# Values stationary in the last attention layer of a two-layer transformer kernel, its sums from a product with ones, and a router written in fewer instructions

## The chip, the cores and the metric

The kernel runs on all eight cores of one Trainium2 chip. Each core works on two of the sixteen batch elements (called batch 0 and batch 1 below) and never talks to another core. The time of a run is that of its slowest core, in device microseconds. Below, the engines have the names of the profile: PE is the matrix engine, PEld its weight loads, DVE the vector engine, ACT the scalar engine, POOL is GpSimd, SP issues most transfers.

## The reference

Two layers, each adding an attention and a feed-forward result to its input. Layer 0 has causal attention with 16 heads of 64 and, beside it, attention routed to two of four experts per token. Layer 1 is where most of the change lies: causal attention whose scores are clamped with a tanh, and a feed-forward with a sine in it.

```
    def _L1_attn_ref(x, Wq, Wk, Wv, Wo):
...
        sim = jnp.einsum('bhid,bhjd->bhij', q, k) * SCALE
        sim = SOFTCLAMP * jnp.tanh(sim / SOFTCLAMP)
        causal = jnp.tril(jnp.ones((n, n), dtype=bool))
        sim = jnp.where(causal, sim, jnp.finfo(sim.dtype).min)
        attn = jax.nn.softmax(sim, axis=-1)
        out = jnp.einsum('bhij,bhjd->bhid', attn, v)
        out = out.transpose(0, 2, 1, 3).reshape(b, n, H * DH)
        return jnp.einsum('bnf,df->bnd', out, Wo)
...
        logits = x @ router_w + router_b
        probs = jax.nn.softmax(logits, axis=-1)
        _, top2 = jax.lax.top_k(probs, 2)
...
    xn = _layernorm(x, axis=-1)
    x = x + _L0_attn_ref(xn, ...) + _L0_ffn_ref(xn, ...)
    xn = _layernorm(x, axis=-1)
    x = x + _L1_attn_ref(xn, ...) + _L1_ffn_ref(xn, ...)
```

A sequence has 256 tokens (two blocks of 128) and a width of 128. The 16 heads go in 8 pairs, since two heads of 64 fill 128 partitions.

## The kernel before

All work stands in one table, `ORDER`, a list of 265 steps such as `1:Co:3`: the batch element, the kind of step, its number. Every engine runs through the whole table in this order and does its own part of each step, waiting on semaphores where it needs another engine's part. So the table sets the order of each engine's queue, and a step that is late on one engine holds everything behind it on that engine.

The kinds that matter here, with their lines. Layer 0: `Na`, `N0`, `T0` are the layer norm and the transpose of the input; `RL` computes the router's logits (PE, then `DVE` L1073 to L1077); `RO` is the routing itself, `route()` at L1019 to L1051, all on DVE, one for each batch element, each instruction waiting for the one before it through `link`; its outcome (`chosen`, `barred`, `shares`) is turned by PE in `RQ`, `RK` (L515) and `RW` (L520). `W:...` splits a weight into a high and a low part: ACT makes the high part (L755), and DVE (L1059) or POOL (L921) subtracts it from the raw one. `Aq`, `Ak`, `Av` are the projections, `As` the scores, `Ae` exponentials on ACT and their scaling on POOL, `At` the transposes of the probabilities (PE L574), `Ao` their product with the values (L584: values stationary, 64 columns for each head). `Av` is taken out of PSUM by DVE (L1103), with its bias. `Fp`, `Fv`, `Fm`, `Fs`, `Fn`, `Fo` are the routed attention; `Fo` sums and multiplies (L687) and DVE takes a reciprocal of 512 columns for it (L1183). `X1` (L696, L701, L705) is the output product of layer 0 and the norm of layer 1.

Layer 1, for each batch element: `T1`; `Cp` (projection of queries and keys of a pair), `Cv` (values, taken out of PSUM by ACT, L825), `Cs` (scores with keys on the partitions, PE L597; ACT takes tanh and exp, L843 and L846; POOL masks two diagonal blocks with one instruction, L937), `Co` (the product with the values), `Ct`, and `Hp`, `Hs`, `Hr` (the feed-forward). In `Co` the probabilities are stationary and the values move. A value block holds 64 columns of a head and one column of ones, and a window of 128 columns is streamed, so that the sum of the probabilities comes out as column 64:

```
607:    oo = o[:, (2 * qb + e) * WIDE:(2 * qb + e + 1) * WIDE]
609:    mm = pe.matmul(oo, pp[:, qb, e, :], v_window(j, 0, 2 * p + e), start=True, stop=(qb == 0))
611:        mm = pe.matmul(oo, pp[:, 2, e, :], v_window(j, 1, 2 * p + e), start=False, stop=True)
```

The result has queries on the partitions. DVE takes the reciprocal of 4 sums (L1143) and scales two blocks of 128 columns (L1145) into `an`; `Ct` lets PE transpose two pairs (L619), and ACT writes them to `at` (L830). `X2` and `X3` (L721, L726, L734) are the output products; `X3` of both elements ends the program.

PSUM is split in two rings. Projections, `At`, `Ao`, `Fo`, `Co`, `Ct` and `Hp` take turns in four banks (`PROJ`): a step may start only when the step four turns before has been taken out. Scores (`As`, `Fm`, `Fs`, `Cs`, `X1`, `X2`) take turns in two double banks. Probabilities of the causal heads have three buffers (`NPA`).

## Time and profile before

| | us |
|---|---|
| median of the three runs shown | 257.44 |
| lowest and highest | 255.9, 257.68 |
| the profiled execution, slowest core | 257.19 |
| its span (first to last instruction), core 2 | 255.3 |
| spans of the eight cores | 247.3 to 255.3 |

The profile shows one core, the slowest, which is core 2. The span leaves out 1.9 us of the execution's time. DVE was busy for 179.4 us, ACT for 148.8 and POOL for 90.5. A matmul of float32 operands stands in the trace as two records; a transpose, or a matmul of the split (fp32r) parts, as one. Busy times of PE overlap a little where matmuls are pipelined, so a step's cost is better read as the distance from its first record to the next step's.

### The profile page before, as it was taken

The numbers are of one execution on the slowest core, as the hardware profiler recorded it, in microseconds if no ns is written. First come the engines' busy times: TensorE is split into PE (matmuls) and PEld (weight loads), VectorE is DVE, ScalarE is ACT, GpSimd is POOL, SyncE is SP. The second block draws the span as 40 slices with busy tenths as digits, with TensorE's granted clock in tenths as the row PEclk, the third lists the DMA queues.
The fourth block names the chain that finished last, engine by engine and source line by source line (L and its number), as shares of the span: only waits on it lengthen the run. The fifth ranks groups of instructions, "written<-read, shape, count | busy, mean of one in ns | idle before, by whom it ended". The sixth has DMA issues, their size and how long they took to land.

```text
span 255.3 us, 5541 instructions; the slowest of 8 cores (247.3 to 255.3 us)
## 1 busy us (share of the span) xinstructions
PE 233.5 (91%) x1962; PEld 166.9 (65%) x1962; DVE 179.4 (70%) x449; ACT 148.8 (58%) x322; POOL 90.5 (35%) x138
## 2 busy tenths in 40 slices
PE   0868999999958999999999999999999999979995
PEld 0646776765345774645595756747465997979995
DVE  6797598799997599585865798685926287783121
ACT  2353858777760895965548753636272177996500
POOL 4460759062490318736065413403040430121100
PEclk9995699999995999999999999999999999999999
DMA  6990000200000000000500000000000120000001
GB/s 127 254 320 26 3 1 0 85 1 4 0 3 0 1 3 1 3 0 3 167 0 1 3 0 3 0 4 0 3 0 3 35 89 3 0 3 0 5 0 41
DMA packets 5194, 7.60 MB, mean 30 GB/s; under 512 B 672, under 2 KB 3888, under 8 KB 5168
## 3 DMA queue, kind: packets, MB, share of 16 engines
q1 hardware_dynamic: 4864, 7.21, 9.5%
q8 instruction: 16, 0.26, 0.4%
q10 hardware_dynamic: 304, 0.04, 0.1%
q14 instruction: 10, 0.08, 0.1%
HBM read 6.99 MB, written 0.26 MB: 28 GB/s over the span
## 4 chain that ended last, share of the span: by engine, by line
PE 75%; DVE 15%; issue 4%; ACT 3%; DMA 2%; POOL 0%; SPq 0%; DVEq 0%; ACTq 0%
PE ps L475 13%; PE ps L687 10%; PE ps L663 6%; PE ps L563 5%; PE ps L584 5%; PE ps L609 5%; PE ps L574 4%; PE ps L597 4%; PE ps L696 3%; PE ps L647 3%; DVE chosen L1043 2%; PE ps L539 2%; PE ps L611 2%; PE ps L726 2%; PE ps L705 2%
## 5 line engine op out<-in xcount | busy, mean ns | idle before, releaser
L876 ACT ACTIVATE probs_f<-ps 128x1024 f32<-128x1024 f32 x32 | 31.0, 1022 | 24.4 <-PE ps L666 24.4
L1175 DVE TENSOR_REDUCE chosen<-ps 128x4 fp32r<-128x1024 f32 x32 | 37.7, 1221 | 6.9 <-PE ps L654 6.7
L931 POOL TENSOR_SCALAR probs_a<-probs_a,over_q 128x128 f32<-128x128 f32 x64 | 27.2, 445 | 36.4 <-DVE over_q L1124 36.4
L802 ACT ACTIVATE probs_a<-probs_a,nmax_q 128x128 f32<-128x128 f32 x64 | 28.2, 446 | 3.8 <-DVE nmax_q L1117 3.8
L1183 DVE RECIPROCAL of<-ps 128x512 f32<-128x512 f32 x8 | 26.8, 3347 | 2.0 <-PE ps L687 2.0
L937 POOL TENSOR_SCALAR_AFFINE_SELECT probs_a<-probs_a 128x512 f32<-128x512 f32 x16 | 10.5, 654 | 42.7 <-ACT probs_a L846 42.7
L962 POOL TENSOR_TENSOR of<-of,w_bc 128x512 f32<-128x512 f32 x8 | 10.6, 1320 | 39.5 <-DVE of L1186 39.5
L843 ACT ACTIVATE probs_a<-ps 128x768 f32<-128x768 f32 x16 | 12.9, 809 | 17.1 <-PE ps L597 17.0
L1117 DVE CUSTOM_DVE_ANT_0 probs_a<-ps,later 128x128 f32<-128x128 f32 x64 | 18.7, 353 | 3.8 <-PE ps L563 3.8
L609 PE MATMUL ps<-v,probs_a 128*128 128x128 f32 x128 | 20.2, 280 | 0.0
L663 PE MATMUL ps<-qs,kf 32*128 32x512 f32 x128 | 18.2, 638 | 1.4 <-issue 1.3
L574 PE MATMUL ps<-ident,probs_a 128*128 128x128 f32 x96 | 14.8, 293 | 3.9 <-DVE kf L1158 3.9
L609 PEld LDWEIGHTS ps<-v,probs_a 128*128 128x128 f32 x128 | 16.8, 191 | 1.7 <-issue 1.1
L574 PEld LDWEIGHTS ps<-ident,probs_a 128*128 128x128 f32 x96 | 11.2, 148 | 7.3 <-DVE kf L1158 4.1
L687 PE MATMUL ps<-probs_f,ones 128*32 128x512 f32 x128 | 15.4, 598 | 0.0
L563 PE MATMUL ps<-qk 64*128 64x128 f32 (+1 forms) x128 | 15.2, 374 | 0.1
L687 PE MATMUL ps<-probs_f,vf 128*32 128x512 f32 x128 | 15.2, 592 | 0.0
L949 POOL TENSOR_TENSOR qs_r<-qf,sel_bc 128x512 fp32r<-128x512 f32 x8 | 10.2, 1273 | 13.6 <-ACT qf L856 13.6
L1143 DVE RECIPROCAL ra<-ps 128x4 f32<-128x4 f32 x16 | 2.9, 181 | 16.8 <-PE ps L611 16.7
L584 PE MATMUL ps<-by_key,v 128*64 128x256 f32 (+1 forms) x128 | 14.2, 349 | 0.4 <-DVE by_key L1133 0.4
L1097 DVE COPY qk<-ps 128x512 f32<-128x512 f32 x16 | 10.6, 686 | 4.7 <-PE ps L475 4.6
L846 ACT ACTIVATE probs_a<-probs_a 128x768 f32<-128x768 f32 x16 | 13.5, 845 | 0.5
(189 smaller groups left out, 575.4 us busy)
## 6 DMA issues: line engine op xcount, KB each, us to landing
...
```

The lines of the kernel that those rows point to most:

```text
L475: mm = pe.matmul(o, a, b, start=(n == 0), stop=(n == 2))
L563: mm = pe.matmul(o[:, e, a:a + b], q[r, a:a + P], k[r, 0:b], start=True, stop=True)
L574: mm = pe.transpose(proj(j, r)[:, c], pp[:, e, c], ident)
L584: mm = pe.matmul(o[DH * e:DH * (e + 1), kb * P:SEQ], v[:, j, kb, 2 * p + e, 0:DH], kt[:, e, 0:2 * P] if kb == 0 else kt[:, e, 2 * P:3 * P] ...
L609: mm = pe.matmul(oo, pp[:, qb, e, :], v_window(j, 0, 2 * p + e), start=True, stop=(qb == 0))
L663: pe.matmul(bank[h], kf[tile[h], j, buf, c], qs[tile[h], j, buf, :], start=True, stop=False)
L687: mm = pe.matmul(proj(j, r)[HROWS * h:HROWS * (h + 1), :], lhs, probs_f[:, h, kb * SLOTS:(kb + 1) * SLOTS], start=(kb == 0), stop=(kb == 1))
L802: ins = nc.scalar.activation(pp[:, e, c], pp[:, e, c], ACT.Exp, scale=-1.0, bias=nmax_q[:, b, e, qb:qb + 1], accum_out=sums_q[:, b, e, qb: ...
L876: nc.scalar.activation(probs_f[:, 2 * n:2 * n + 2, s[2] * SLOTS:(s[2] + 1) * SLOTS], scores(j, r), ACT.Exp, scale=ROUTED_SCALE).then_inc(f ...
L931: ins = nc.gpsimd.tensor_scalar(pp[:, e, c], pp[:, e, c], over_q[:, b, e, qb:qb + 1], 1.0, ALU.mult, ALU.mult)
L1175: nc.vector.tensor_reduce(top[:, 2 * n:2 * n + 2, :, EXPERTS:AUX].rearrange("p h c o -> p h (c o)"), scores(j, r).rearrange("p a (b c) -> ...
L1183: nc.vector.reciprocal(of[:], proj(j, sums)).then_inc(freed(j, sums), 1)
```

## The change

Layer 1: `Co` is turned round. The values are stationary (64 columns for each head), the probabilities move, as `Ao` does it in layer 0; the result has the head's columns on the partitions, so it needs no transpose. `Ct` and its ACT copy are gone, the tile `an` too. The sums now come from a product with a 128 by 64 tile of ones, so that each of the 64 partitions of a head gets them. POOL adds the two key blocks of the second query block after its mask (a new tensor_tensor of 256 columns, `fold1_done`); the product with ones reads, for each head, the first query block's probabilities and this sum. DVE takes the reciprocal of 256 columns (not of 4) and multiplies 256 columns in one instruction straight into `at`. The layout of `probs_a` is by head now.

Router: `route()` handles both token blocks and all four copies of the rows in one instruction each, and makes `shares` in one step; 26 instructions become 13. POOL now waits at `RO` until the routing is done.

Loads and layer 0: the value bias of layer 0 is added as a column when `Ao` is taken out (the probabilities sum to one), and no longer as rows when `Av` is; so 768 KB of bias rows become 256 KB. Weights come in as separate, contiguous arrays for each chunk. Two of four `Av` blocks of each element are taken out by ACT. `l1_v` is loaded early, without a wait on SP. The columns of ones and the zero tails in `v` are gone, with five memsets.

`ORDER` is another list throughout, with 8 steps fewer. For example its first lines:

```diff
-0:Na 1:Na 0:N0 0:BQ 0:W:rt 1:N0 0:T0 0:W:l0_qk0 1:T0 0:W:l0_v 0:RL 0:RO 0:Aq:0 0:Ak:0 0:W:ffn_qk 0:K 0:Aq:1 0:W:ffn_v
+0:K 0:Na 1:Na 0:N0 1:N0 0:W:rt 0:T0 0:BQ 0:W:l0_qk0 1:T0 0:RL 0:RO 0:W:ffn_qk 0:Aq:0 0:Ak:0 0:Ak:1 0:W:l0_v 0:Aq:1
...
+V_BY_SCALAR = (1, 3)
...
-                    pe.wait_ge(set_up, SET_UP + 1)
                     pp = probs_a[:, PROBS.bank(j, ("Cs", p)), :, :, :]
+                    for kb in range(BLKS):
+                        for e in range(2):
+                            pe.matmul(o[DH * e:DH * (e + 1), kb * P:SEQ], v[:, j, kb, 2 * p + e, :],
+                                      pp[:, e, 0:BLKS, :] if kb == 0 else pp[:, e, BLKS, :], start=(kb == 0), stop=(kb == 1))
+
+                    pe.wait_ge(fold1_done, MASKED[j, ("Cs", p)])
                     for e in range(2):
-                        for qb in range(BLKS):
-                            oo = o[:, (2 * qb + e) * WIDE:(2 * qb + e + 1) * WIDE]
-                            mm = pe.matmul(oo, pp[:, qb, e, :], v_window(j, 0, 2 * p + e), start=True, stop=(qb == 0))
-                            if qb:
-                                mm = pe.matmul(oo, pp[:, 2, e, :], v_window(j, 1, 2 * p + e), start=False, stop=True)
-                    mm.then_inc(done, 1)
-                elif kind == "Ct":
...
+                        mm = pe.matmul(o[DH * e:DH * (e + 1), SEQ:2 * SEQ], ones[:], pp[:, e, 0:BLKS + 2:BLKS + 1, :],
+                                       start=True, stop=True)
...
-                    nc.scalar.activation(at[:, j, s[1], :], proj(j, s)[:, 0:SEQ], ACT.Copy).then_inc(freed(j, s), 1)
-                elif kind == "Cv":
+                    nc.scalar.activation(at[:, j, s[1], :], proj(j, s)[:, 0:SEQ], ACT.Identity, bias=column("v0", s[1])
+                                         ).then_inc(freed(j, s), 1)
+                elif kind in ("Av", "Cv") and (kind == "Cv" or s[1] in V_BY_SCALAR):
...
+                elif kind == "RO":
+
+                    pool.wait_ge(routes_ready, ROUTED[j, ("RL",)])
...
+                    pool.wait_ge(mask_done, MASKED[j, s])
+                    nc.gpsimd.tensor_tensor(pp[:, :, BLKS + 1, :], pp[:, :, 1, :], pp[:, :, BLKS, :], ALU.add
+                                            ).then_inc(fold1_done, 1)
...
+                ranks = rank[:].rearrange("p b (o e) -> p b o e", o=1).to_broadcast([P, BLKS, GH, EXPERTS])
                 for c in range(2):
-                    mine = slice(c * BLKS, (c + 1) * BLKS)
-                    for h in range(GH):
-                        r = slice(HROWS * h, HROWS * h + EXPERTS)
-                        nc.vector.tensor_scalar(chosen[:, j, mine, r], rank[:], float(c), -1.0, ALU.is_equal, ALU.mult)
-                    ins = nc.vector.tensor_scalar(shares[:, :, c, :], rank[:], float(c), None, ALU.is_equal)
-                link(ins)
-                for h in range(GH):
-                    r = slice(HROWS * h, HROWS * h + EXPERTS)
-                    nc.vector.tensor_scalar(barred[:, j, :, r], rank[:], 1.5, FAR, ALU.is_gt, ALU.mult)
+                    to = chosen[:, j, c * BLKS:(c + 1) * BLKS, :].rearrange("p b (h r) -> p b h r", h=GH)[:, :, :, 0:EXPERTS]
+                    nc.vector.tensor_scalar(to, ranks, float(c), -1.0, ALU.is_equal, ALU.mult)
...
-                    p = s[1]
-                    if p >= 2:
-                        full(dve, j, ("Ct", (p - 2) // 2))
-                    o = proj(j, s).rearrange("p (n c) -> p n c", c=WIDE)
                     if (j, s) in OUTPUT_BEFORE:
                         read(dve, *OUTPUT_BEFORE[j, s])
-                    link(nc.vector.reciprocal(ra[:].rearrange("p (n o) -> p n o", o=1), o[:, :, DH:DHV]))
-                    for b in range(BLKS):
-                        ins = nc.vector.tensor_tensor(
-                            an[:, j, p % 2, b, :].rearrange("p (e d) -> p e d", e=2), o[:, 2 * b:2 * b + 2, 0:DH],
-                            ra[:, 2 * b:2 * b + 2].rearrange("p (e o) -> p e o", o=1).to_broadcast([P, 2, DH]),
-                            ALU.mult)
-                    ins.then_inc(freed(j, s), 1)
+                    link(nc.vector.reciprocal(ra[:], proj(j, s)[:, SEQ:2 * SEQ]))
+                    nc.vector.tensor_tensor(at[:, j, s[1], :], proj(j, s)[:, 0:SEQ], ra[:], ALU.mult).then_inc(freed(j, s), 1)
```

How this stands in the engines' queues, at three places. First, PE at the end of the program, around the output product of batch 0 (`probs_a` are the probabilities, `an` the scaled result, `y` and `at` operands of the output product). Before:

```order
L619 MATMUL ps<-ident,an 128x128 x4
L721 MATMUL ps<-y,probs_f 128x128 x8
L726 MATMUL ps<-y,at 128x128 x12
L609 MATMUL ps<-v,probs_a 128x128 x2
L611 MATMUL ps<-v,probs_a 128x128
```

The same place of the changed kernel (its line numbers are its own; L593 and L598 are `Co`):

```order
L593 MATMUL ps<-probs_a,v 64x256 x2
L593 MATMUL ps<-probs_a,v 64x128 x2
L598 MATMUL ps<-probs_a,ones 64x256 x2
L701 MATMUL ps<-y,probs_f 128x128 x8
L706 MATMUL ps<-y,at 128x128 x12
```

A pair has six matmuls in both; the four transposes for each two pairs are gone.

Second, DVE in the middle of layer 0, where batch 1 is routed. Before, the last rows ahead of the routing and its first five (eleven more rows of it follow, down to L1050, and then `kf` L1158):

```order
L1089 TENSOR_SCALAR qk<-ps,col 128x512
L1175 TENSOR_REDUCE chosen<-ps 128x2x2 x2
L1124 RECIPROCAL over_q<-sums_q 128x4
L1059 TENSOR_TENSOR w_l_lo<-y,w_l_hi 128x1024
L1183 RECIPROCAL of<-ps 128x512
L1186 TENSOR_TENSOR of<-ps,of 128x512
L1124 RECIPROCAL over_q<-sums_q 128x4
L1022 TENSOR_REDUCE r<-ex 128x2
L1023 RECIPROCAL r<-r 128x2
L1024 TENSOR_TENSOR pr<-ex,r 128x8
L1028 TENSOR_TENSOR less<-pr 128x16
L1029 TENSOR_TENSOR same<-pr 128x16
```

The changed kernel, the whole routing of batch 1 and the row ahead of it:

```order
L1077 COPY v<-ps 128x512 x2
L1003 TENSOR_REDUCE r<-ex 128x2
L1004 RECIPROCAL r<-r 128x2
L1005 TENSOR_TENSOR pr<-ex,r 128x8
L1008 TENSOR_TENSOR less<-pr 128x32
L1009 TENSOR_TENSOR same<-pr 128x32
L1012 TENSOR_TENSOR same<-same,tie 128x32
L1013 TENSOR_TENSOR less<-less,same 128x32
L1014 TENSOR_REDUCE rank<-less 128x8
L1021 TENSOR_SCALAR chosen<-rank 128x8x4 x2
L1023 TENSOR_SCALAR max_r<-rank 128x8x4
L1025 SCALAR_TENSOR_TENSOR shares<-rank,pr 128x2x4 x2
```

It now stands behind two value blocks and well ahead of the first 512-column reciprocal; before, it stood right behind that one.

Third, DVE in layer 1 of batch 1, behind the sine's products (`probs_f` with `amp`). Before, one pair is a reciprocal of 4 and two products:

```order
L1222 SCALAR_TENSOR_TENSOR probs_f<-probs_f,amp 128x256 x8
L1143 RECIPROCAL ra<-ps 128x4
L1145 TENSOR_TENSOR an<-ps,ra 128x128 x2
L1143 RECIPROCAL ra<-ps 128x4
L1145 TENSOR_TENSOR an<-ps,ra 128x128 x2
L1097 COPY qk<-ps 128x512 x2
```

The changed kernel:

```order
L1186 SCALAR_TENSOR_TENSOR probs_f<-probs_f,amp 128x256 x8
L1073 COPY qk<-ps 128x512
L1112 RECIPROCAL ra<-ps 128x256
L1113 TENSOR_TENSOR at<-ps,ra 128x256
L1112 RECIPROCAL ra<-ps 128x256
L1113 TENSOR_TENSOR at<-ps,ra 128x256
```

Six pairs in a row stand there now, with no copy between them.

## Rows read from the trace of the kernel before

**Rows 1.** The page: busy time, share of the span, instructions of PE.
```profile
PE 233.5 (91%) x1962; PEld 166.9 (65%) x1962; DVE 179.4 (70%) x449; ACT 148.8 (58%) x322; POOL 90.5 (35%) x138
```

**Rows 2.** Spans and granted clock of two of the cores.
```profile
core 0: 247.3 us, clock 0.993
...
core 2: 255.3 us, clock 0.966
```

**Rows 3.** What PE waited for, behind the first input: total, times, longest.
```profile
PE ps L574 <- DVE kf L1158: 3.9, 1, 3.9
PE ps L515 <- DVE shares L1050: 2.7, 1, 2.7
PE ps L619 <- DVE an L1145: 1.4, 1, 1.4
```

**Rows 4.** Stages of core 2: length, busy time (instructions) by engine, granted clock.
```profile
20.00:30.00 10.00, 10.00 (x34) 7.09 (x35) 7.02 (x33) 6.32 (x22) 2.88 (x4) 0.52 0.02 6
70.00:85.00 15.00, 11.12 (x80) 7.87 (x74) 12.03 (x41) 5.99 (x13) 6.14 (x8) 0.77 0.01 2
```

**Rows 5.** The same stages of core 0.
```profile
20.00:30.00 10.00, 10.00 (x84) 7.61 (x83) 9.16 (x24) 7.80 (x26) 7.01 (x11) 1.00 0.02 4
70.00:85.00 15.00, 13.90 (x116) 10.42 (x117) 12.03 (x48) 9.64 (x33) 3.25 (x8) 0.89 0.01 2
```

**Rows 6.** PE's timeline late in layer 1: start, length, line, records.
```profile
232.91 1.03 PE L619 MATMUL ps<-ident,an 128*128 128x128 f32 x8
233.78 0.61 PE L609 MATMUL ps<-v,probs_a 128*128 128x128 f32 x4
...
235.12 0.61 PE L609 MATMUL ps<-v,probs_a 128*128 128x128 f32 x4
```

**Rows 7.** From the chain that ended last: start, length, line.
```profile
107.47 3.59 PE ps L687 x32
...
119.19 0.80 PE ps L584 x8
```

**Rows 8.** DVE by line and shape: count, busy, mean ns.
```profile
L1183 DVE RECIPROCAL of<-ps 128x512 f32<-128x512 f32 x8 | 26.8, 3347 | 2.0 <-PE ps L687 2.0
...
L1145 DVE TENSOR_TENSOR an<-ps,ra 128x128 f32<-128x128 f32 x32 | 7.8, 286 | 0.6
...
L1143 DVE RECIPROCAL ra<-ps 128x4 f32<-128x4 f32 x16 | 2.9, 181 | 16.8 <-PE ps L611 16.7
...
L1068 DVE TENSOR_TENSOR xt_lo<-ps,xt_hi 128x256 fp32r<-128x256 f32 x4 | 1.7, 421 | 1.8 <-ACT xt_hi L764 1.8
```

**Rows 9.** POOL by line and shape.
```profile
L937 POOL TENSOR_SCALAR_AFFINE_SELECT probs_a<-probs_a 128x512 f32<-128x512 f32 x16 | 10.5, 654 | 42.7 <-ACT probs_a L846 42.7
...
L964 POOL TENSOR_TENSOR y<-of 128x256 f32<-128x256 f32 x8 | 6.3, 788 | 0.6
```

**Rows 10.** Timeline of DVE and POOL while batch 0 is routed.
```profile
10.21 2.38 POOL L921 TENSOR_TENSOR w_l_lo<-probs_f,w_l_hi 128x1024 fp32r<-128x1024 f32 x1 [3.19 <-ACT w_l_hi L755]
...
10.48 2.13 DVE L1077 TENSOR_TENSOR lg<-lg,r 128x8 f32<-128x8 f32 x1
...
14.99 2.58 DVE L1043 TENSOR_SCALAR chosen<-rank 128x8 fp32r<-128x8 f32 x4
...
19.55 0.23 DVE L1050 TENSOR_TENSOR shares<-shares,pr 128x8 f32<-128x8 f32 x2
```

**Rows 11.** DVE's timeline while batch 1 is routed.
```profile
70.08 0.13 DVE L1022 TENSOR_REDUCE r<-ex 128x2 f32<-128x8 f32 x1
...
77.18 0.24 DVE L1050 TENSOR_TENSOR shares<-shares,pr 128x8 f32<-128x8 f32 x2
```

**Rows 12.** Longer stages of core 2, columns as in group 4.
```profile
30.00:120.00 90.00, 85.07 (x747) 54.39 (x746) 74.49 (x195) 61.35 (x169) 44.85 (x74) 0.96 0.02 7
...
150.00:202.00 52.00, 50.74 (x476) 32.30 (x475) 33.45 (x42) 22.31 (x29) 13.62 (x15) 1.00 0.01 1
202.00:253.00 51.00, 49.06 (x419) 45.69 (x418) 27.11 (x80) 31.51 (x46) 8.05 (x12) 1.00 0.05 17
```

More of the change, by code:

```diff
@@ L442, in _ @@
                 load(name, dst, src)
+            load_chunk("l1_v")
             for j, s in PROGRAM:
-                if s == ("W", "l1_v"):
-                    for i in range(BATCH):
-                        for n in range(4):
-                            read(sp, i, ("Av", n))
-                    load_chunk("l1_v")
-                elif s == ("LV",):
+                if s == ("LV",):
                     for key in last_of([(0, ("Ao", p)) for p in range(PAIRS)]):
@@ L722, in run @@
                                       stop=False)
-                    made(j, *[("Ct", m) for m in range(PAIRS // 2 - 1)])
+                    made(j, *[("Co", m) for m in range(PAIRS - 2)])
                     for m in range(PAIRS - 2):
@@ L754, in run @@
                             full(act, i, product)
-                    nc.scalar.activation(part(W[w][0]), raw, ACT.Copy).then_inc(w_hi, 1)
+                    hi = part(W[w][0])
+                    nc.scalar.activation(hi, like(raw, hi), ACT.Copy).then_inc(w_hi, 1)
                 elif kind == "K":
@@ L959, in run @@
                         for i in range(BATCH):
-                            for value in [("Av", n) for n in range(4)] + [("Fv", 0), ("Fv", 1)]:
-                                read(pool, i, value)
+                            for b in range(BLKS):
+                                read(pool, i, ("Fv", b))
                     nc.gpsimd.tensor_tensor(of[:], of[:], w_bc[:, j, :], ALU.mult).then_inc(weighed, 1)
@@ L1024, in route @@
                 link(nc.vector.tensor_tensor(pr[:], ex[:], over_experts(r2[:]), ALU.mult))
-                for b in range(BLKS):
-                    mine = pr[:, b, :].rearrange("p (e o) -> p e o", o=1).to_broadcast([P, EXPERTS, EXPERTS])
-                    other = pr[:, b, :].rearrange("p (o e) -> p o e", o=1).to_broadcast([P, EXPERTS, EXPERTS])
-                    nc.vector.tensor_tensor(less[:, b, :, :], mine, other, ALU.is_lt)
-                    ins = nc.vector.tensor_tensor(same[:, b, :, :], mine, other, ALU.is_equal)
-                link(ins)
+                mine = pr[:].rearrange("p b (e o) -> p b e o", o=1).to_broadcast([P, BLKS, EXPERTS, EXPERTS])
+                other = pr[:].rearrange("p b (o e) -> p b o e", o=1).to_broadcast([P, BLKS, EXPERTS, EXPERTS])
+                nc.vector.tensor_tensor(less[:], mine, other, ALU.is_lt)
+                link(nc.vector.tensor_tensor(same[:], mine, other, ALU.is_equal))
                 less_, same_ = (a[:].rearrange("p b e o -> p (b e o)") for a in (less, same))
@@ L1097, in run @@
                     nc.vector.tensor_copy(qk[:, QK1.bank(j, s), :], proj(j, s)).then_inc(freed(j, s), 1)
-                elif kind == "Av":
+                elif kind == "Av" and s[1] not in V_BY_SCALAR:
                     b, half = s[1] // 2, s[1] % 2
                     full(dve, j, s)
-                    dve.wait_ge(loaded["bias_v"], 16)
-                    bias = b_v0[:, 512 * half:512 * (half + 1)]
-                    nc.vector.tensor_tensor(v[:, j, b, 8 * half:8 * half + 8, 0:DH],
-                                            *(a.rearrange("p (h d) -> p h d", h=8) for a in (proj(j, s), bias)),
-                                            ALU.add).then_inc(freed(j, s), 1)
+                    nc.vector.tensor_copy(v[:, j, b, 8 * half:8 * half + 8, :], proj(j, s).rearrange("p (h d) -> p h d", h=8)
+                                          ).then_inc(freed(j, s), 1)
                 elif kind == "As":
```

159 lines of the change are left out of this document (71 added, 88 removed).

## The prediction

> **What bounds the kernel now.** Read the page's busy shares first: PE is busy for 91% of the span, no other engine for more than 70% [rows 1]. So the time is PE's work plus the places where PE stands still or runs slowly, and the list of PE's waits names those behind the first input: one wait of 3.9 us in the middle of layer 0, one of 2.7 us for the first routing, one of 1.4 us for `an` in layer 1 [rows 3]. Then compare the cores. They run the same program, yet core 0 ends after 247.3 us and core 2 after 255.3 [rows 2]. The stages show why: from 20 to 30 us both have PE busy throughout, but core 0 gets through 84 instructions at a granted clock of 1.00 and core 2 through 34 at 0.52, which is the lower of the two levels, 1.2 instead of 2.4 GHz [rows 4, 5]. This stretch follows the 2.7 us wait; the second such stretch (0.77 on core 2, 0.89 on core 0) holds and follows the wait of 3.9 us. Before both, PE had been standing. A wait thus costs its own length on every core and, on those where the clock falls, some time at half speed behind it, and the slowest core is one where that happened twice. From 150 us on the granted clock is 1.00 and PE is busy for 50.7 of 52 and 49.1 of 51 us [rows 12].
>
> **The change, part by part.** The sum is made against the profiled execution, 257.2 us with a span of 255.3 on core 2; that is 0.2 us below the median of the runs shown, so the result may be read as a median.
>
> *No `Ct`.* Eight records (two `Ct`) take from 232.91 to 233.78, so one takes 0.44 us [rows 6]; eight of them are 3.5 us of PE, all on the engine that bounds. ACT loses eight copies, which were hidden.
>
> *`Co` turned round.* Before, a pair is 12 records of 128 columns; one pair starts at 233.78 and the next at 235.12, 1.34 us later [rows 6]. Now the eight records of the product have the shape of `Ao`, 0.80 us [rows 7]. The product with ones (64 columns stationary, 256 moving, two heads) has no row. Nearest is `Fo`: 32 records of 512 columns onto four column groups take 3.59 us [rows 7]; if four run side by side that is 8 turns of 0.45 us for 512 columns, 0.22 for 256. Two heads side by side, two records each, give two turns, 0.45 us. If they did not run side by side it would be four turns, 0.9. I take 0.47, since `Ao` with the same two column groups does overlap: by the same turns its 0.80 would be 0.67 overlapped and 1.34 not. So a pair costs 1.27 us; 16 pairs gain 1.1 us, and at the other end (0.9) lose 5.8. Both ends stay for the range.
>
> *The fold on POOL.* Mask 0.65 us, then an addition of 256 columns, 0.79 us [rows 9]. It is needed only for the second half of `Co`, 0.8 us after the first has started, so it is covered wherever PE reaches `Co` at mask time or later. POOL was busy 8 of 51 us in the last stage [rows 12] and gets 9 us for its 12 folds there: nothing queues. Without that cover it would cost up to 0.8 us in a pair. I take 0.3 twice, where two `Cs` follow ACT's sine and table loads closely.
>
> *DVE in layer 1.* This is the dear part. A reciprocal of 512 columns takes 3.35 us, one of 4 takes 0.18 [rows 8]; 256 columns are between, and near proportional to 512: 1.67 us. With the product of 256 columns (0.42) a pair needs 2.09 us of DVE, where it needed 0.18 + 2 x 0.29 = 0.75. Sixteen pairs add 21 us. In the table 12 pairs, of both elements, lie after `X1` of batch 1, where 11 lay before. DVE's 27.1 us of that stage become 27.1 - 8.3 + 25.1 + 0.7 (one more copy) = 44.6 of about 51 [rows 12], 87%. In the stage before it, DVE goes from 33.5 to about 38 of 52. So DVE does not become the bound in the sum, but PE will wait for a PSUM bank where the four of the ring are all held by steps that DVE has yet to take out. I followed the queues from `1:X1` on, each step with its duration: such waits come at `1:Cv:3` (0.6), `1:Cv:0` (0.5), `1:Cp:2` (0.7), and at `1:Cs:7`, whose copy stands on DVE behind the sine's products (about 0.6), with 0.6 for the folds and some small ones: 3.4 us, where the stage has 1.4 now [rows 3]. Cost 2.0 us net. The end itself is covered: the last pair's 2.1 us on DVE lie beside `1:X2` on PE.
>
> A rule of the Trainium skill bears on this price. "VectorE: DVE Perf Modes", section "First, the fixed hardware budget", says that the reciprocal is an iterative divide with a repeat count of 8. Eight cycles at that page's 0.96 GHz would be an estimate of 2.13 us for 256 columns, and 5.5 us more of DVE in the last stage. The trace's row of 512 columns disagrees (6.5 ns a column, not 8.3), and the sum goes by the row.
>
> *The first routing.* DVE's tiny instructions stretch under POOL: L1077 works on 8 columns and takes 2.13 us, and ends when POOL's subtraction ends (12.6); one of four L1043 does the same (2.58 us for four) [rows 10]. The skill states this as a lock: "SBUF — State Buffer", section "Who interferes with whom", says that DVE and GpSimd share a port pair, and whoever comes second is blocked for the whole instruction. Here the trace agrees, and the new wait of POOL at `RO` is aimed at it. Of the routing's 19.8 - 10.5 = 9.3 us about 4.5 are such blocks; of the rest, 26 instructions become 13 of about 0.19. So `routes_ready` comes near 13.6 instead of 19.8. Meanwhile PE has four projections and the logits of batch 1, until some 15 us: the wait of 2.7 us is gone, and with it the half-speed stretch. On core 2 a clock of 0.52 over 10 us means 10 x 2 x 0.48 = 9.6 us at the lower level, where half is lost: 4.8 are given back [rows 4]. Together 7.5; on core 0, which kept 1.00 [rows 5], only the wait. What is late next is POOL's `w_ffn_lo` (2.4 us from 13.7 on, wanted at about 17): covered by 1 us. The bound below is nothing, if PE then stands for something else there.
>
> *The second routing.* It runs from 70.1 to 77.4, 7.3 us [rows 11], behind a 3.35 us reciprocal, and PE stands 3.9 us for what DVE has behind it [rows 3]. With 13 instructions and POOL waiting it takes about 2.5, and it stands elsewhere, ahead of the first `Fo`. I count the wait of 3.9 as gone, and the half-speed stretch: 15 x 2 x 0.23 = 6.9 us at half speed [rows 4], 3.4 back. Together 7.3.
>
> *Small parts.* Four of eight `Av` go from DVE to ACT: each is about 0.7 us off DVE, which was busy for 74.5 of 90 us there, and hidden on ACT, which was for 61.4 [rows 12]. The loads were ahead of their uses but for the first ones, which are unchanged. Five memsets are 0.3 us ahead of the first input's arrival: nothing. `0:K` now heads ACT's queue, and waits for the last of three small loads; the input's chain through DVE gives it 2 us. The new order of layer 0 moves nearly every step, with no row for what it brings; I allow 2.5 us for new small waits, from nothing to 8.
>
> The sum: 257.2 - 3.5 - 1.1 - 7.5 - 7.3 + 2.0 + 2.5 = 242.3. The other way, from core 0, which lost little to the clock: 247.3 + 1.9 = 249.2; less 4.6 for PE's work, some 2 for its wait in the first routing (core 2 has 2.7), 3.9 and 1.7 (15 x 0.11) in the second; plus 4.5: 241.5. The two meet, as they should: without the stretches all cores are alike. I take 242.
>
> **Rivals.** *The middle wait stays.* The routing moves, but `Fo`'s reciprocal of 3.35 us still stands ahead of what PE wants from DVE, and PE stands 3 to 4 us with its slow stretch behind it somewhere else. For it: DVE's 74.5 of 90 us [rows 12], in an order that can't be left. Against: the routing of 7.3 us was twice as long as the reciprocal. Time 242 + 6 = 248. Chance 0.18.
>
> *DVE bounds layer 1.* If the reciprocal of 256 costs 2.1, or my hand-followed waits are too kind, the last 50 us grow by 5: 247. For it: 87% busy in order, and each pair on PE (2.0 with its `Cs`) is shorter than on DVE (2.1). Against: projections and output products lie between. Chance 0.13.
>
> *Both*, or the product with ones not overlapped as well: 253. Chance 0.08.
>
> *Slower.* One mechanism: every pair's 2.1 us on DVE stands on the path, because PE's next step needs the bank or buffer that the pair holds. 242 + 16 x 2.1 = 276. It decides from (257.2 - 242) / 16, about 1 us a pair, on. Against: ring of four banks, three buffers. Chance 0.07.
>
> *The gains are not what they seem*: half-speed stretches of together 10 us and more come on some core elsewhere, behind other waits, as they did on core 2 behind two of them, and the time ends within 1%: 0.05.
>
> **How the numbers follow.** Likeliest (236 to 246): 0.49. Rivals with 247 to 253: 0.39 as above. About 1% is what a measurement of this kernel can tell from no change. Faster by over 1% (below 254.9): 0.49 + 0.18 + 0.13 + 0.07 of the 0.08 = 0.87; within 1%: 0.05 + 0.01 = 0.06; slower: 0.07. The range 236 to 251 holds the likeliest and the first two rivals, 0.80.
>
> **What would show it.** The wait of PE at the turned `chosen` (L515 before) is under 1 us and the granted clock stays at 1.00 from 20 us on, on every core; the spans of the cores lie within 3 us of each other. The routing takes under 3 us on DVE. No wait of over 2 us stands in the middle. The reciprocal of 256 columns reads near 1670 ns, a pair on PE near 1.27 us. DVE is busy for 43 to 46 us of the last 50, and PE's waits there sum to about 3.5. The prediction is wrong if PE's list of waits shows several of 1 us for `at` or `qk` in layer 1, or if the clock falls again behind some wait.

## The result, and the profile after

| | before | after |
|---|---|---|
| time, median (us) | 257.17 (255.9 to 257.68, 4 runs) | 243.17 (242.84 to 244.11, 4 runs) |
| profiled execution (us) | 257.2 | 243.06 |
| its slowest core's span | 255.3 (core 2) | 241.3 (core 1) |

The ratio is 0.948, 95% interval 0.943 to 0.953: 14.0 us less, where 15.2 (to 242.0) had been predicted, and inside the range. Some executions of any of these kernels are disturbed (the cores of a die show a lower granted clock and the time is longer), so every time below is of the others; in the profiled execution of the kernel before it is cores 4 to 7 that are longer by this measure, and the rows are of cores 0 and 2. The page of the kernel after, busy time by engine, against [rows 1]:

```profile
PE 223.8 (93%) x1930; PEld 151.7 (63%) x1930; DVE 193.2 (80%) x399; ACT 146.8 (61%) x318; POOL 101.2 (42%) x153
```

PE has 9.7 us less of it and DVE 13.8 us more. Three of the cores (span, granted clock), against [rows 2]:

```profile
core 0: 238.7 us, clock 1.000
core 1: 241.3 us, clock 0.986
core 2: 241.1 us, clock 0.986
```

The spread of 8 us over the eight cores has become 2.6. What PE waited for on core 1, behind the first input (total, times, longest), against [rows 3]:

```profile
PE ps L583 <- DVE qk L1073: 2.3, 1, 2.3
...
PE ps L512 <- ACT one_r L751: 0.7, 1, 0.7
...
PE ps L461 <- DVE at L1113: 0.5, 1, 0.5
PE ps L593 <- POOL probs_a L915: 0.5, 2, 0.3
```

The wait of 2.7 us for the first routing is gone and that of 3.9 us for `kf` is at most 0.2. A new one of 2.3 us has come, for a copy of `qk` in layer 1. The early stages of core 2, columns as in [rows 4]:

```profile
20.00:30.00 10.00, 10.00 (x75) 7.46 (x74) 7.61 (x20) 8.41 (x27) 9.45 (x13) 0.83 0.01 2
70.00:85.00 15.00, 14.57 (x149) 8.61 (x147) 13.95 (x26) 11.06 (x34) 10.82 (x16) 1.00 0.00 1
```

75 and 149 records of PE stand where [rows 4] had 34 and 80. In the first stage the granted clock is 0.83, so part of it ran at the lower level of 1.2 GHz. Ahead of it PE waits 1.4 us on this core for `one_r`, ACT's copy of what `RQ` made; cores 4 and 7 show the same (1.3 and 1.4 us; 0.83 and 0.85). The first routing on DVE's timeline, core 0 (start, length):

```profile
9.69 0.17 DVE L1049 TENSOR_TENSOR lg<-ps,col 128x8 f32<-128x8 f32 x1 [0.55 <-PE ps L461]
...
10.92 0.17 DVE L1005 TENSOR_TENSOR pr<-ex,r 128x8 f32<-128x8 f32 x1
...
12.12 0.27 DVE L1021 TENSOR_SCALAR chosen<-rank 128x32 fp32r<-128x32 f32 x2
...
12.38 0.24 DVE L1025 SCALAR_TENSOR_TENSOR shares<-rank,pr 128x8 f32<-128x8 f32 x2
```

It takes 2.9 us, from 9.69 to 12.62, and no instruction is stretched. The 9.3 us of [rows 10] are counted from the third instruction on (`lg<-lg,r`); from there it is 2.5 us here, and from the first instruction the kernel before took 9.7. DVE by line and shape (count, busy, mean ns), against [rows 8], and PE's product and ones of the turned `Co`:

```profile
L593 PE MATMUL ps<-probs_a,v 128*64 128x256 f32 (+1 forms) x128 | 14.5, 348 | 0.5 <-POOL probs_a L915 0.5
...
L598 PE MATMUL ps<-probs_a,ones 128*64 128x256 f32 x64 | 10.2, 398 | 0.0
```

```profile
L1112 DVE RECIPROCAL ra<-ps 128x256 f32<-128x256 f32 x16 | 28.0, 1753 | 3.6 <-PE ps L598 2.8
L1147 DVE RECIPROCAL of<-ps 128x512 f32<-128x512 f32 x8 | 26.8, 3344 | 2.5 <-PE ps L667 2.5
...
L1113 DVE TENSOR_TENSOR at<-ps,ra 128x256 f32<-128x256 f32 x16 | 6.8, 425 | 0.5
...
L1186 DVE SCALAR_TENSOR_TENSOR probs_f<-probs_f,amp 128x256 f32<-128x256 f32 x8 | 5.5, 758 | 0.0
```

The reciprocal takes 1753 ns (1670 were predicted) and one pair follows the next on DVE at 2.3 us (2.09 predicted).

**Where the time now goes.** The last stage of layer 1, core 1 and then core 0 (columns as above):

```profile
208.00:216.00 8.00, 7.50 (x72) 5.23 (x70) 7.72 (x12) 6.17 (x8) 2.66 (x4) 1.00 0.01 2
216.00:224.00 8.00, 5.70 (x39) 3.48 (x35) 7.83 (x11) 5.33 (x7) 3.46 (x6) 0.72 0.00 1
224.00:232.00 8.00, 8.00 (x66) 7.11 (x64) 5.61 (x6) 0.00 (x0) 0.95 (x2) 0.85 0.01 2
```

```profile
216.00:224.00 8.00, 5.69 (x54) 4.38 (x51) 7.83 (x11) 5.20 (x6) 3.46 (x6) 1.00 0.00 1
224.00:232.00 8.00, 7.80 (x72) 6.67 (x71) 7.48 (x8) 0.00 (x0) 0.82 (x2) 1.00 0.01 2
```

DVE has hardly a gap from 208 to 224 us: it is busy for 7.7 and 7.8 of 8 us. PE stands for 2.3 us in the second row, on every core. Core 0 keeps its clock behind that and ends at 238.7; core 1 drops to the lower level (1.2 GHz) for part of these 16 us and ends at 241.3. From 216 to 224 us six of the eight cores show a clock between 0.72 and 0.85, and cores 0 and 6 show 1.00. The timeline of core 0 shows the wait itself:

```profile
213.62 5.53 DVE L1186 SCALAR_TENSOR_TENSOR probs_f<-probs_f,amp 128x256 f32<-128x256 f32 x8
...
216.66 0.92 PE L583 MATMUL ps<-qk 64*128 64x256 f32 x8
...
219.07 0.68 DVE L1073 COPY qk<-ps 128x512 f32<-128x512 f32 x1
...
219.89 0.92 PE L583 MATMUL ps<-qk 64*128 64x256 f32 x8 [2.31 <-DVE qk L1073]
```

The copy of `1:Cp:7` is queued behind the eight products of `0:Hs`, and PE's `1:Cs:7` needs it.

### The profile page after: what moved, and what is told of

It is laid out like the page before. It is cut to its first block, busy times and chain, and to the rows that moved or that the text cites. A ratio compares the mean times of both kernels' runs of the same rounds, so it can differ in the third digit from the quotient of the medians.

```text
span 241.3 us, 5396 instructions; the slowest of 8 cores (238.7 to 241.3 us)
## 1 busy us (share of the span) xinstructions
PE 223.8 (93%) x1930; PEld 151.7 (63%) x1930; DVE 193.2 (80%) x399; ACT 146.8 (61%) x318; POOL 101.2 (42%) x153
## 4 chain that ended last, share of the span: by engine, by line
PE 65%; DVE 17%; issue 7%; ACT 6%; DMA 2%; POOL 2%; ACTq 0%; DVEq 0%; POOLq 0%
PE ps L667 10%; PE ps L461 10%; PE ps L643 6%; PE ps L525 6%; DVE ra L1112 4%; PE ps L560 4%; PE ps L549 4%; PE ps L570 3%; PE ps L627 3%; PE ps L593 2%; PE ps L583 2%; PE ps L706 2%; ACT probs_a L783 2%; PE ps L701 2%; DMA spread<-in_consts 2%
## 5 line engine op out<-in xcount | busy, mean ns | idle before, releaser
L908 POOL TENSOR_SCALAR probs_a<-probs_a,over_q 128x128 f32<-128x128 f32 x64 | 26.0, 426 | 36.0 <-DVE over_q L1097 36.0
L1112 DVE RECIPROCAL ra<-ps 128x256 f32<-128x256 f32 x16 | 28.0, 1753 | 3.6 <-PE ps L598 2.8
L1147 DVE RECIPROCAL of<-ps 128x512 f32<-128x512 f32 x8 | 26.8, 3344 | 2.5 <-PE ps L667 2.5
L821 ACT ACTIVATE probs_a<-ps 128x768 f32<-128x768 f32 x16 | 12.9, 806 | 11.8 <-PE ps L583 11.6
L583 PE MATMUL ps<-qk 64*128 64x256 f32 (+1 forms) x128 | 14.6, 358 | 2.3 <-DVE qk L1073 2.3
L667 PE MATMUL ps<-probs_f,vf 128*32 128x512 f32 x128 | 15.2, 592 | 0.0
L583 PEld LDWEIGHTS ps<-qk 64*128 64x128 f32 x128 | 11.4, 194 | 5.8 <-issue 3.6
L593 PE MATMUL ps<-probs_a,v 128*64 128x256 f32 (+1 forms) x128 | 14.5, 348 | 0.5 <-POOL probs_a L915 0.5
L549 PE MATMUL ps<-qk 64*128 64x128 f32 (+1 forms) x128 | 14.1, 347 | 0.6 <-ACT probs_f L854 0.4
L560 PE MATMUL ps<-ident,probs_a 128*128 128x128 f32 x96 | 13.5, 278 | 0.0
L560 PEld LDWEIGHTS ps<-ident,probs_a 128*128 128x128 f32 x96 | 10.6, 141 | 4.2 <-issue 2.9
L646 PE MATMUL ps<-max_r,bar_r 5*128 5x512 f32 x64 | 13.1, 791 | 0.0
```

The lines of the kernel that those rows point to most:

```text
L549: mm = pe.matmul(o[:, e, a:a + b], q[r, a:a + P], k[r, 0:b], start=True, stop=True)
L560: mm = pe.transpose(proj(j, r)[:, c], pp[:, e, c], ident)
L583: mm = pe.matmul(oo[:, e, :], kq[r, SEQ + kb * P:SEQ + (kb + 1) * P], kq[r, kb * P:SEQ], start=True, stop=True)
L667: mm = pe.matmul(proj(j, r)[HROWS * h:HROWS * (h + 1), :], lhs, probs_f[:, h, kb * SLOTS:(kb + 1) * SLOTS], start=(kb == 0), stop=(kb == 1))
L908: ins = nc.gpsimd.tensor_scalar(pp[:, e, c], pp[:, e, c], over_q[:, b, e, qb:qb + 1], 1.0, ALU.mult, ALU.mult)
L1112: link(nc.vector.reciprocal(ra[:], proj(j, s)[:, SEQ:2 * SEQ]))
```

## The experiments

Theory at this point: the routing gave most of the gain, and the last stage is bound by DVE's queue. The rival: PE still bounds it, and the gain is the PE work of `Ct` that has gone. All times are medians. The experiments were made in three groups of four, and beside them the kernel before was at 257.6, 257.7 and 257.1 us. The kernel after was not run again in them, so its 243.2 us is compared across groups, between which the kernel before moved by 0.6 us.

### The routing alone

The kernel before with the new `route` and this wait in POOL's program:

```diff
+                elif kind == "RO":
+
+                    pool.wait_ge(routes_ready, ROUTED[j, ("RL",)])
```

> The kernel before with two edits only: the routing written with the fewer instructions of the kernel after, and POOL waiting for the routes at RO. Theory A (each of PE's two routing waits is the routing's own length, under POOL's lock): the first routing on DVE takes 3 us instead of 9.3, PE's wait of 2.7 us is gone and the clock of every core stays at 1.00 from 20 to 30 us; the second wait of 3.9 us falls to 1 or less: 245 to 249 us. Rival B (the second wait belongs to the reciprocal of 512 columns and the order around it): only the first part comes, 249 to 253 us. Rival C (half-speed stretches come back behind other waits): 254 to 257 us.

245.8 us, ratio 0.955 (0.947 to 0.962): 11.8 us of the whole gain come from this. On core 6, its slowest, PE's waits that answer to [rows 3] are:

```profile
PE ps L619 <- DVE an L1143: 1.5, 1, 1.5
...
PE ps L574 <- DVE kf L1156: 0.7, 1, 0.7
```

The wait for the first routing is gone, the 3.9 us for `kf` are 0.7, and on core 2 the two stages of [rows 4] now read 86 and 153 records:

```profile
20.00:30.00 10.00, 10.00 (x86) 7.51 (x82) 8.95 (x21) 8.09 (x26) 7.54 (x12) 1.00 0.02 7
70.00:85.00 15.00, 15.00 (x153) 9.93 (x154) 12.96 (x50) 13.61 (x51) 6.76 (x17) 1.00 0.01 2
```

Theory A holds, with two misses. Core 4 has a clock of 0.83 in the first of these stages, behind a wait of 1.3 us for `one_r`. And the routing takes 5 us there, not 3. One subtraction of POOL stands ahead of `0:RO` in the old order and still stretches an operation on 8 columns (core 0, start and length):

```profile
11.16 2.38 POOL L924 TENSOR_TENSOR w_l_lo<-probs_f,w_l_hi 128x1024 fp32r<-128x1024 f32 x1 [4.07 <-ACT w_l_hi L755]
...
11.61 1.95 DVE L1027 TENSOR_TENSOR pr<-ex,r 128x8 f32<-128x8 f32 x1
```

The new order puts that `W` behind `RO`, which is why the kernel after needs only 2.9 us. The two halves apart, first the shorter `route` without the wait:

> The kernel before with the shorter routing alone (13 instructions of DVE in the place of 26); POOL does not wait for the routes, so it may subtract while DVE routes. Both parts together gave 245.8 against 257.6 us. Theory A (the two parts work on one thing, POOL's lock over tiny instructions, and half of the instructions means half of the chances to be caught): 247 to 251 us, the first routing near 6 us long. Rival B (the instruction count is what matters, the lock a matter of 2 us): 245.5 to 246.5 us. Rival C (without the wait nothing is gained): 256 to 258 us.

Two executions count here, 251.0 and 252.3 us, too few for an interval: at the upper end of A's range or above it, and 5.4 to 6.8 us below the kernel before. On core 0 the routing takes 8.2 us, with PE's waits at 1.9 (routes) and 2.9 us (`kf`); on core 2, where only one operation was caught, it takes 4.6. Then the wait without the shorter `route`:

> The kernel before with POOL's wait for the routes at RO alone; the routing keeps its 26 instructions. Theory A: the first routing takes 26 x 0.19 = 5 us and PE's wait of 2.7 us goes, the second one 5 us and PE still stands 1.5 to 2 us there: 247 to 251 us. Rival B (only the shorter routing gains): 255 to 258 us, POOL's deferred subtractions making PE wait in the routing's place.

247.8 us, ratio 0.961 (0.956 to 0.966); theory A. The wait of three lines alone gives 9.9 us, both edits 11.8. The shorter `route` alone gave 5.4 to 6.8, so the two overlap: they work on the same waits. The same wait taken out of the kernel after:

```diff
-                elif kind == "RO":
-
-                    pool.wait_ge(routes_ready, ROUTED[j, ("RL",)])
```

> The kernel after without POOL's wait for the routes, in the new order. In the old order the wait alone brought 9.9 us and the shorter routing alone some 4. Theory A (POOL's subtractions again block the routing in its new place: the first one takes 5 to 7 us instead of 2.9, and PE stands 1 to 3 us with the clock low behind it): 245 to 250 us. Rival B (in the new order nothing waits for the routes so soon): 242.5 to 243.5 us.

247.7 us, ratio 0.964 (0.959 to 0.969), 4.5 more than the kernel after: theory A, with the routing at 7.7 us on core 0 where A had 5 to 7. DVE's timeline of that core has the stretched operations back, and POOL's has the subtractions beside them:

```profile
11.87 2.31 DVE L1010 TENSOR_TENSOR less<-less,same 128x32 f32<-128x32 f32 x1
...
14.44 2.38 DVE L1018 TENSOR_SCALAR chosen<-rank 128x32 fp32r<-128x32 f32 x2
...
17.35 0.23 DVE L1022 SCALAR_TENSOR_TENSOR shares<-rank,pr 128x8 f32<-128x8 f32 x2
```

```profile
11.72 2.41 POOL L899 TENSOR_TENSOR w_ffn_lo<-at,w_ffn_hi 128x1024 fp32r<-128x1024 f32 x1 [5.06 <-ACT w_ffn_hi L736]
14.36 2.34 POOL L899 TENSOR_TENSOR w_l_lo<-probs_f,w_l_hi 128x1024 fp32r<-128x1024 f32 x1 [0.23 <-ACT w_l_hi L736]
```

PE stands 3.0 us for `shares` and the granted clock of that core from 20 to 30 us is 0.68. What shows the block is the pair: 0.19 us for that `less` with POOL waiting, 2.31 with POOL at work, and it ends (14.18) when POOL's subtraction does (14.13).

### The order and the `Co` change, two by two

The new code under the old order table (without its `Ct` words):

```diff
-0:K 0:Na 1:Na 0:N0 1:N0 0:W:rt 0:T0 0:BQ 0:W:l0_qk0 1:T0 0:RL 0:RO 0:W:ffn_qk 0:Aq:0 0:Ak:0 0:Ak:1 0:W:l0_v 0:Aq:1
...
+0:Na 1:Na 0:N0 0:BQ 0:W:rt 1:N0 0:T0 0:W:l0_qk0 1:T0 0:W:l0_v 0:RL 0:RO 0:Aq:0 0:Ak:0 0:W:ffn_qk 0:K 0:Aq:1 0:W:ffn_v
...
```

> The code of the kernel after in the order table of the kernel before (its Ct steps left out). What it misses against the kernel after is the new order alone. Theory A (the order of layer 0 brings part of the gain, by placing routings and deferred work where nothing waits): 247 to 251 us, with PE again waiting more than 2 us somewhere between 60 and 80 us. Rival B (the gain of layer 0 comes from the shorter routing and the rebuilt loads; the order is worth nothing there): 241 to 245 us, and no wait of PE over 2 us in the middle.

251.3 us, ratio 0.975 (0.969 to 0.982), just above A's range, but not in A's place: nothing over 1 us is waited for between 60 and 80 us. The waits are in layer 1, for what DVE owes (core 2):

```profile
PE ps L593 <- DVE at L1113: 2.7, 1, 2.7
...
PE ps L461 <- DVE at L1113: 1.8, 1, 1.8
PE ps L583 <- DVE qk L1073: 1.7, 1, 1.7
```

And the kernel after with the old `Co` and `Ct`:

```diff
+        an = sb("an", [P, NAN, BLKS, P])
...
-                    link(nc.vector.reciprocal(ra[:], proj(j, s)[:, SEQ:2 * SEQ]))
-                    nc.vector.tensor_tensor(at[:, j, s[1], :], proj(j, s)[:, 0:SEQ], ra[:], ALU.mult).then_inc(freed(j, s), 1)
+                    link(nc.vector.reciprocal(ra[:].rearrange("p (n o) -> p n o", o=1), o[:, :, DH:DHV]))
...
```

> The kernel after with the causal layer's products as before: values moving, an in ten slots, Ct steps put in behind the pairs they turn. PE's work grows by 3.5 + 1.7 us (eight Ct of 0.44, pairs of 1.34 in place of 1.23), DVE's falls by about 16 x 1.6 = 25 us, POOL loses its folds. Theory A (the last stage of the kernel after is bound by DVE's queue, 48 of 55 us busy): the change of Co brings nothing or less there, and this kernel takes 240 to 244 us, with PE busy for all but 1.5 us of the last stage. Rival B (PE still bounds it, and DVE costs a few small waits): 246 to 249 us.

245.5 us, ratio 0.954 (0.946 to 0.961), between the two theories. The `Ct` steps were put into an order made without them, so this is not the best that the old `Co` could do there. With the run of the routing alone this makes a table (the cell at the top left is without the rebuilt loads and the copies of `Av` that moved to ACT):

| | old `Co`, with `Ct` | new `Co` |
|---|---|---|
| old order | 245.8 | 251.3 |
| new order | 245.5 | 243.2 |

So the new order and the rebuilt loads together bring nothing by themselves (0.3 us, far inside the intervals). The cells of the first row also differ in the loads and the `Av` copies, but the traces say where their 5.5 us arise. The last record of `1:X1`'s product with `wout` starts at 185.9 and 185.2 us in the one (cores 0 and 2) and at 186.0 and 186.4 in the other; from there to the end it is 56.3 and 56.2 us against 60.6 and 63.2. Eleven of the sixteen pairs lie there. So the new `Co` costs about 5.5 us in the old order. In the new one it gains 2.3 (the times of the two kernels do not overlap, the intervals of their ratios do). A part of its gain is lost to the clock: over the four runs of each kernel, 23 of 32 core spans have a mean clock of 0.999 or more with the old `Co`, with a median of 242.7 us, and only 10 of 32 with the new one, with 238.6. The order is what makes room for DVE's pairs.

### What the reciprocal costs

```diff
-                    link(nc.vector.reciprocal(ra[:], proj(j, s)[:, SEQ:2 * SEQ]))
+                    link(nc.vector.reciprocal(ra[:, 0:4], proj(j, s)[:, SEQ:SEQ + 4]))
```

> The kernel after with a reciprocal of 4 columns in the place of 256 in every causal pair; the other factors stay at one, so that most of the normalisation is left out. DVE loses 16 x 1.57 = 25 us, 12 pairs of it in the last stage. Theory A (DVE bounds the last stage): the stage goes from 55 to about 50 us, PE's stand of 2.3 us behind 1:Cp:7 goes, and the clock of every core stays at 1.00 there: 237 to 239 us. Rival B (PE bounds it, and the waits are for folds and activations): 241.5 to 243 us.

238.3 us, ratio 0.925 (0.918 to 0.932): theory A. Without DVE's 25 us the new `Co` would gain 7.2 us over the old one (245.5 to 238.3); with them 4.9 are given back. From the start of the last record of `1:X1`'s product with `wout` (180.3 us in the kernel after, 181.6 here, both core 0) to the end it is 54.6 us, and 58.4 in the kernel after. On core 0 one wait is left in that stage:

```profile
PE ps L593 <- DVE qk L1073: 0.7, 1, 0.7
```

### Taking work off DVE, or one step out of its queue

The copies `Cp` of batch 1 by ACT:

```diff
-                elif kind == "Cp":
+                elif kind == "Cp" and not (j == 1):
                     full(dve, j, s)
...
+                    nc.scalar.activation(qk[:, QK1.bank(j, s), :], proj(j, s), ACT.Copy).then_inc(freed(j, s), 1)
```

> The kernel after with the eight copies Cp of batch 1 taken out of PSUM by ACT instead of DVE: 8 x 0.68 = 5.5 us off DVE, which was busy for 48 of the last 55 us, on to ACT. Theory A (DVE's queue bounds the last stage; a reciprocal of four columns in every pair gave 4.9 us): 239 to 241 us, and PE's stand of 2.3 us behind 1:Cp:7 is gone. Rival B (the same banks are now held by steps that wait in ACT's order behind tanh, exp and sine): 242.5 to 245 us.

239.9 us, ratio 0.930 (0.927 to 0.933), against 0.948 for the kernel after: 3.3 us better than it. A part of this is the clock: 28 of 32 core spans keep theirs here (counted as above), with a median of 237.5 us against the 238.6, so between such cores it is 1.1 us. Theory A: the wait for `qk` is gone, and in the last stage core 0 has

```profile
PE ps L593 <- POOL probs_a L922: 1.0, 2, 0.8
PE ps L461 <- DVE at L1120: 0.5, 1, 0.5
PE ps L706 <- DVE at L1120: 0.5, 1, 0.5
```

All sixteen copies by ACT:

> The kernel after with all sixteen copies Cp by ACT, batch 0's too. Batch 0's lie between 120 and 184 us, where PE waits less than 1 us in all although DVE is busy 46 of 60 us. Theory A (work taken off an engine where nobody waits for it is worth nothing): as with batch 1's alone, 239 to 240.5 us. Rival B (DVE's queue in front of the last stage carries over into it): 237.5 to 239 us. Rival C (ACT's copies stand behind its exponentials there and PE waits): 241 to 243 us.

239.6 us, ratio 0.933 (0.927 to 0.939), the same as with eight. From 120 to 180 us PE was busy for 58.8 of 60 us in either case, though DVE's share there fell from 46.6 us (eight copies moved) to 42.6: nobody waited for it. Theory A. One word of the order moved:

```diff
-1:Cs:3 1:Cs:1 0:Co:3 1:Hp:0 1:Cv:1 1:Hp:1 1:Cs:0 1:Cv:0 1:Cv:2 1:Cp:6 1:Cp:2 1:Cp:5 1:Cp:4 1:Co:3 1:Co:1 0:Hs 1:Cs:5
-1:Cs:6 1:Cp:7 1:Co:0 1:Cs:4 1:Co:5 0:Hr 1:Hr 1:Co:6 1:Cs:2 1:Cs:7 1:Co:4 0:X2 1:Co:2 1:Co:7 1:X2 0:X3 1:X3
+1:Cs:3 1:Cs:1 0:Co:3 1:Hp:0 1:Cv:1 1:Hp:1 1:Cs:0 1:Cv:0 1:Cv:2 1:Cp:6 1:Cp:2 1:Cp:5 1:Cp:4 1:Co:3 1:Co:1 1:Cp:7 0:Hs
+1:Cs:5 1:Cs:6 1:Co:0 1:Cs:4 1:Co:5 0:Hr 1:Hr 1:Co:6 1:Cs:2 1:Cs:7 1:Co:4 0:X2 1:Co:2 1:Co:7 1:X2 0:X3 1:X3
```

> The kernel after with one step moved in the order table: 1:Cp:7 stands ahead of 0:Hs, so that DVE takes it out of PSUM before the eight products of the sine (L1186 x8, 5.5 us). Theory A (the stand of 2.3 us behind that copy, and the granted clock of 0.72 over the 8 us after it, are a matter of this one place): 240 to 241.5 us, with the clock at 1.00 in the last stage. Rival B (DVE is late anyway, and the stand moves to the next bank): 242.5 to 244 us.

242.2 us (242.2 to 242.5), ratio 0.940 (0.936 to 0.943): between A and B. The clock keeps 1.00 in the last stage on all cores, as A says, and the stand of 2.3 us is gone; but shorter ones appear, as B says (core 4):

```profile
PE ps L701 <- ACT probs_a L821: 1.1, 1, 1.1
PE ps L593 <- POOL probs_a L915: 1.0, 2, 0.8
PE ps L706 <- DVE at L1113: 0.6, 1, 0.6
```

Only the last of them is for DVE. The first two are for ACT's tanh and POOL's mask, so B had the sign right but, for the most part, not the engine.

### The fold on POOL

Sums by PE over both key blocks, no addition on POOL:

```diff
-                    pe.wait_ge(fold1_done, MASKED[j, ("Cs", p)])
-                    for e in range(2):
-                        mm = pe.matmul(o[DH * e:DH * (e + 1), SEQ:2 * SEQ], ones[:], pp[:, e, 0:BLKS + 2:BLKS + 1, :],
-                                       start=True, stop=True)
+                    for kb in range(BLKS):
+                        for e in range(2):
+                            mm = pe.matmul(o[DH * e:DH * (e + 1), SEQ + kb * P:2 * SEQ], ones[:],
+                                           pp[:, e, 0:BLKS, :] if kb == 0 else pp[:, e, BLKS, :], start=(kb == 0), stop=(kb == 1))
```

> The kernel after without POOL's addition: the product with ones runs over both key blocks (256 and 128 moving columns a head) and sums them in PSUM. PE gets 16 x 0.22 = 3.5 us more, 2.6 of it in the last stage; POOL loses 16 x 0.76 = 12 us, and with them its blocks of DVE (L1186 took 758 ns in place of 480) and PE's waits of 0.5 us for the folds. Theory A (in the last stage PE has the room, since DVE bounds it, and DVE gets 2 us or so back): 242 to 244 us. Rival B (PE bounds it): 245.5 to 247 us.

240.9 us, ratio 0.938 (0.933 to 0.942): 2.3 us better than the kernel after, and below what either theory gave. PE does more work in less time. DVE in the last stage of core 0:

```profile
L1109 DVE RECIPROCAL ra<-ps 128x256 f32<-128x256 f32 x12 | 21.0, 1753 | 0.9 <-PE ps L598 0.3
...
L1183 DVE SCALAR_TENSOR_TENSOR probs_f<-probs_f,amp 128x256 f32<-128x256 f32 x8 | 4.4, 616 | 0.0
```

The reciprocals are unchanged; the sine's products lose 0.14 us each (758 ns before). From 184 to 232 us, core 0 of this kernel, then of the kernel after:

```profile
184.00:232.00 48.00, 47.57 (x440) 39.29 (x440) 45.23 (x69) 29.79 (x42) 9.38 (x13) 1.00 0.06 18
```

```profile
184.00:232.00 48.00, 44.35 (x381) 34.91 (x380) 45.80 (x68) 29.79 (x42) 17.15 (x24) 1.00 0.06 18
```

DVE is as full in both, and core 0 ends at 238.4 us against 238.7: with DVE as the bound PE's extra work costs nothing. The gain lies mostly on the other cores. The stand of 2.3 us is gone: PE is busy longer and the sine's products take 1.1 us less, and which of the two removes it was not tested apart. No core drops its clock in this stage, and the slowest span is 238.7 instead of 241.3. Counted as above, 24 of 32 core spans keep their clock without the fold, with a median of 237.9 us, where the kernel after has 10 with 238.6. So some 0.7 us is the work and the rest of the 2.3 the clock. With both edits:

> Both edits together: no fold, and the copies Cp of batch 1 by ACT. The latter alone gave 239.9 us. Theory A (with DVE relieved PE is the bound, so that PE's extra 3.5 us now count, less the 1 us that it waited for folds): 241.5 to 243 us, slower than with the copies moved alone. Rival B (DVE still bounds): 238 to 240 us.

241.4 us, ratio 0.940 (0.935 to 0.945), slower than with the copies moved alone (intervals just apart). So the fold is worth about 1.5 us once DVE is relieved and costs 2.3 us where DVE is the bound; between cores that kept their clock the two are 0.6 (237.5 and 238.1) and 0.7 us. That is what theory A says of the sign; the time is 0.1 us below its range.

The best versions are those with the copies on ACT, 239.6 and 239.9 us.

## Why the prediction came out as it did

The time was right to 1.2 us and the range held it, but that closeness is in part luck: the two largest misses, of 3.0 and 2.8 us, had opposite signs. The last column is taken from the groups of experiments and adds up to 14.4.

| term | predicted | measured |
|---|---|---|
| the two routings | -7.5 - 7.3 = -14.8 | -11.8 (alone) |
| new order of layer 0, allowance | +2.5 | -0.3 (with the loads) |
| no `Ct`, cheaper pairs, DVE's waits | -3.5 - 1.1 + 2.0 = -2.6 | -2.3 |

*The routings.* The mechanism stood: the runs with and without POOL's wait show that the block, the wait behind it and the half-speed stretch are one chain. The size was too large by 3 us. The blocks themselves were counted too low (about 4.5 us; `shares` L1044 at 1.24 and `max_r` L1048 at 0.87 were stretched too, which makes 5.7), so the routes came at 12.6 us and not at 13.6. I took core 2 of one execution for the term, and that core does show it (255.3 to 241.4, 13.9 us), but the time is that of the slowest of eight, and in the kernel with the routing alone another core with a clock of 0.993 was the slowest. The claim that the clock would stay at 1.00 from 20 us on for every core missed for cores 2, 4 and 7 (0.83 to 0.85): a wait for `one_r`, of up to 1.4 us, is there instead, since ACT's copy of `RQ`'s product now ends the chain that DVE used to end. No experiment aimed at that wait, but it varies from core to core. In the profiled runs of the kernel after and its seven variants that keep POOL's wait and the new order (one with a step moved, one with `Ct` added), all 12 cores with a lower clock from 20 to 30 us (0.83 to 0.86) had waited 1.2 to 1.4 us for `one_r`; two more with 1.2 us and the 50 with less had 1.00. The claim missed a second time in the last stage, on six cores, and by the prediction's own sign ("if the clock falls again behind some wait") that part of it was wrong.

*The allowance of 2.5 us* was for small waits that did not come. It had no row behind it, and this step failed: with the old `Co` the new order costs nothing that the runs resolve.

*PE's part of `Co`.* A pair takes 0.80 + 0.43 = 1.23 us on PE (1.27 predicted). So 16 x 0.11 + 3.5 = 5.3 us of PE go (4.6 predicted). The run with reciprocals of 4 columns shows 7.2 gained over the old `Co`; the rest is mostly a wait of 1.7 us in front of a `Ct` in the run with the old `Co` (core 0; the profile names no releaser); its like before was the 1.4 us of [rows 3], which my count had set against DVE's waits.

*DVE in layer 1, the term of +2.0 net,* was 3.4 us of waits less the 1.4 of [rows 3]; against the 3.4 stand 4.9 us that the reciprocals cost. The sum of PE's waits in the last stage was right (0.5 + 2.3 + 0.5 + 0.2 = 3.5 us on core 0), their places only in part. Of the four places of the walk PE waited at `1:Cv:3` (0.5) and at `1:Cs:7`, and not at `1:Cv:0` and `1:Cp:2`. It gave `1:Cs:7` 0.6 us and it took 2.3, for three reasons that the rows show: the eight products of the sine take 5.53 us under POOL's folds and masks (758 ns each; 480 in the kernel before, where POOL was idle beside them), the reciprocal takes 1.75 and not 1.67, and a pair follows a pair at 2.3. And here is the step that failed: it left out what the first part of the prediction says of every wait, that some cores drop their clock behind it. The same seven variants, in which that stand is gone, have 1.00 from 200 to 230 us on all eight cores; the kernel after and the one without POOL's wait for the routes, which have it, show 0.89 to 0.94 there on six and seven cores. Core 0 pays 2.5 us (236.2 to 238.7), the slowest core 4.1 (237.2 to 241.3). The rival "DVE bounds layer 1" had the better picture of this stage; its 247 was 3.8 us too high, because it put 5 us on a sum that held 2.0 for DVE's waits already.

*The other rivals.* The middle wait did not stay, and no pair's 2.1 us stood on the path as a rule: 16 of them would have cost 34 us. The experiment in the old order shows how much of it the order decides: there the same `Co` costs 5.5 us.

On the price of the reciprocal the Trainium skill, "VectorE: DVE Perf Modes", section "First, the fixed hardware budget", has the repeat count of 8. With the 0.96 GHz of the same page the estimate for 256 columns was 2.13 us; the row says 1.753. From 256 to 512 columns the rows grow by (3344 - 1753) / 256 = 6.2 ns a column. The measurement decides. On the block under POOL the Trainium skill, "SBUF — State Buffer", section "Who interferes with whom", says that a DVE instruction with two SBUF inputs contends with a GpSimd one that reads SBUF, and that one with at most one does not, outside the perf modes that use both ports. The rows of layer 1 agree on both sides: the sine's products (two SBUF inputs) go from 758 to 616 ns when the fold leaves, while the reciprocal (none) stays at 1753 and the product by `ra` (one) at 425. In the routing `chosen<-rank` has one SBUF input and was stretched all the same (2.38 us in place of 0.27 for two); whether such a mode was in use there, no row shows.
